# Edge network of a two-layer graph kernel: rectifier shared by ScalarE and VectorE for one second product, sums added earlier, first edge product moved ahead

### What does this kernel compute?

```python
def _mlp2(v, W1, b1, W2, b2):
    h = jax.nn.leaky_relu(v @ W1 + b1, negative_slope=0.1)
    return h @ W2 + b2

# layer 0, x (3125, 64), 103125 edges sorted by dst, edge_attr (103125, 32)
x_t = _mlp2(x, W1n, b1n, W2n, b2n)            # 64 -> 128 -> 64
e_t = _mlp2(edge_attr, W1e, b1e, W2e, b2e)    # 32 -> 64 -> 64
msgs = x_t[src] * e_t * dp_scale
aggregated = jax.ops.segment_sum(msgs, dst, num_segments=3125)
x = layernorm(x + layernorm_affine(x + aggregated * res_w))
# layer 1, the same edges: mean of neighbours, one linear layer
h_N = segment_sum(x[src], dst) / jnp.maximum(deg, 1.0)[:, None]
x = layernorm(x + concatenate([x, h_N], axis=1) @ W.T + b)
```

### Which lines change?

ScalarE writes one piece, 0.1·(z+b), for each group (`sloped`), and DVE makes the rectifier whole, max(z+b, 0.1·(z+b)), with one operation on the PSUM tile (`leaky`); the second product of the edge network has two matmuls instead of four. PE runs `hidden` of group g+2 ahead of `edge_rows` of group g+1. DVE adds the sums of a group directly behind the one-hots of the next, makes the rectifier of group g+2 there, and then goes on to the masks and node stages; the counts are added last, as before. The matmuls that run on a tile of ones before the first loads land go from 4 to 8, and 4 more are run between the first two hidden products of the nodes and the third.

```diff
--- before.py
+++ after.py
@@ -21,7 +21,8 @@
 SLOTS = 2
 RING = 4
 SPAN = 20
-WARM = 4
+WARM = 8
+KEEP = 4
 WINDOW = 448
 PAD_DST = 1 << 14
 RUN = 128
@@ -149,7 +150,7 @@
         base_i = shared[D:D + 1, 0:GROUPS].bitcast(I32)
         ident = sb("ident", [P, P])
         cols = sb("cols", [P, 64])
-        b1e_sb, b1e_up, b1e_lo, scl, eps_sb, zero_col, unused = (cols[:, i:i + 1] for i in range(7))
+        b1e_sb, spare, b1e_lo, scl, eps_sb, zero_col, unused = (cols[:, i:i + 1] for i in range(7))
         rw_bc = cols[:, 8:10]
         flags = cols[:, 10:11].bitcast(I32)
         iota_s = cols[:, 16:16 + SPAN]
@@ -227,7 +228,7 @@
         idx = lb("idx", [P, RING, TILES], I32)
         keyf = lb("keyf", [P, SLOTS, 2 * TILES])
         ea = lb("ea", [P, RING, P])
-        hT = lb("hT", [P, SLOTS, 2, 2, P])
+        hT = lb("hT", [P, SLOTS, 2, P])
         xg = lb("xg", [P, RING, TILES, ROW])
         msg = lb("msg", [P, SLOTS, TILES, MC])
         oh_key = lb("oh_key", [P, SLOTS, TILES, KEYS], BF16)
@@ -281,6 +282,7 @@
         ea_landed = [sem(f"ea_landed{j}") for j in range(RING)]
         gathered = [sem(f"gathered{j}") for j in range(RING)]
         h_done = sem("h_done")
+        sloped_done = sem("sloped_done")
         leaky_done = sem("leaky_done")
         et_done = sem("et_done")
         msgs_done = sem("msgs_done")
@@ -453,6 +455,9 @@
         def row_of(v, n):
             return v.rearrange("(a d) -> a d", a=1).to_broadcast([P, n])
 
+        def hidden_of(s):
+            return ps_h[s].rearrange("p (a e) -> p a e", a=2)
+
         def natural(table):
             return table[:, :].rearrange("(b p) d -> p b d", p=P)
 
@@ -704,14 +709,11 @@
                 act.dma_start(g_src[:, :], src_cols).then_inc(g_loaded[layer], 16)
                 act.dma_start(g_dst_i[:, :], dst_cols).then_inc(g_loaded[layer], 16)
 
-            def leaky(g, s):
+            def sloped(g, s):
                 act.wait_ge(h_done, g + 1)
 
                 wait_from(act, et_done, g - 1)
-                z = ps_h[s].rearrange("p (a e) -> p a e", a=2)
-                nc.scalar.activation(hT[:, s, 0, :, :], z, ACT.Relu, bias=b1e_up[:, 0:1], scale=1.0 - SLOPE)
-                nc.scalar.activation(hT[:, s, 1, :, :], z, ACT.Identity, bias=b1e_lo[:, 0:1],
-                                     scale=SLOPE).then_inc(leaky_done, 1)
+                nc.scalar.activation(hT[:, s, :, :], hidden_of(s), ACT.Identity, bias=b1e_lo[:, 0:1], scale=SLOPE).then_inc(sloped_done, 1)
 
             def square(count, y, to):
 
@@ -760,9 +762,9 @@
                 part_one(n)
                 part_two(n)
 
-            act.wait_ge(bias_ready, 3)
+            act.wait_ge(bias_ready, 2)
             for g in range(SLOTS):
-                leaky(g, g)
+                sloped(g, g)
             act.wait_ge(flag_made, 1)
             fast0 = nc.scalar.value_load(flags[0:1, 0:1], min_val=0, max_val=1)
             with act.If(fast0 == 1):
@@ -777,7 +779,7 @@
                 def ahead(g, j, turn):
                     if exists(g + SLOTS):
                         copy_keys(g + SLOTS, j % SLOTS)
-                        leaky(g + SLOTS, j % SLOTS)
+                        sloped(g + SLOTS, j % SLOTS)
                     for c in clear_at(g):
                         if (c + 1) * P > MC0:
                             act.wait_ge(near_done, LAST_JOB[DRAWN[FIXED_LAST]] + 1)
@@ -842,8 +844,12 @@
 
             pe.wait_ge(zeroed, 1)
             ones = msg[:, :, :, :].rearrange("p s k c -> p (s k c)")
-            for _ in range(WARM):
-                nc.tensor.matmul(ps[:, 7, 0:2 * P], ones[:, 0:P], ones[:, 0:2 * P], start=True, stop=True)
+
+            def warm(count):
+                for _ in range(count):
+                    nc.tensor.matmul(ps[:, 7, 0:2 * P], ones[:, 0:P], ones[:, 0:2 * P], start=True, stop=True)
+
+            warm(WARM)
 
             def node_hidden(c):
                 b0, nb = CHUNKS[c]
@@ -865,6 +871,7 @@
             pe.wait_ge(first_loaded, 16 * 2)
             node_hidden(0)
             node_hidden(1)
+            warm(KEEP)
             pe.wait_ge(second_loaded, 16)
             for c in range(2, CH + 2, 2):
                 for d in range(c, min(c + 2, CH)):
@@ -874,7 +881,7 @@
             pe.wait_ge(node_sum, CH)
             pe.wait_ge(consts, CONSTS)
             pe.wait_ge(zeroed, 1)
-            pe.wait_ge(bias_ready, 4)
+            pe.wait_ge(bias_ready, 3)
 
             def hidden(g, j, turn):
                 sl = j % SLOTS
@@ -893,9 +900,7 @@
                 nc.tensor.matmul(ps_e[sl], ones_row[:, :], b2e_rows.rearrange("a k d -> a (k d)"), start=True, stop=False)
                 pe.wait_ge(leaky_done, g + 1)
                 for a in range(2):
-                    for part in range(2):
-                        mm = nc.tensor.matmul(ps_e[sl][:, a * P:(a + 1) * P], hT[:, sl, part, a, :], w2e_bd[:, :],
-                                              start=False, stop=(a == 1 and part == 1))
+                    mm = nc.tensor.matmul(ps_e[sl][:, a * P:(a + 1) * P], hT[:, sl, a, :], w2e_bd[:, :], start=False, stop=(a == 1))
                 mm.then_inc(et_done, 1)
 
             def adjacency(g, j, turn):
@@ -1003,10 +1008,10 @@
                 def step(g, j, turn):
 
                     sl, nx = j % SLOTS, (j + 1) % SLOTS
+                    if exists(g + 2):
+                        hidden(g + 2, (j + 2) % RING, turn + (j + 2) // RING)
                     if exists(g + 1):
                         edge_rows(g + 1, nx, True)
-                    if exists(g + 2):
-                        hidden(g + 2, (j + 2) % RING, turn + (j + 2) // RING)
                     if last_of(g):
                         adjacency(g, j, turn)
                         sums(g, sl)
@@ -1141,7 +1146,6 @@
             tiles = "p (g k) -> p g k"
             dve.wait_ge(consts, CONSTS)
             nc.vector.tensor_scalar(b1e_lo[:, :], b1e_sb[:, :], SLOPE, None, ALU.mult).then_inc(bias_ready, 1)
-            nc.vector.tensor_scalar(b1e_up[:, :], b1e_sb[:, :], 1.0 - SLOPE, None, ALU.mult).then_inc(bias_ready, 1)
 
             dve.wait_ge(idents, 2)
             link(nc.vector.tensor_copy(b2e_hi[:, :, :], b2e_sb[:, :, :]))
@@ -1160,6 +1164,14 @@
                 ins = nc.vector.tensor_tensor(table_part(2, upper)[0], rows, mid, ALU.subtract)
             ins.then_inc(table_parts, 1)
 
+            def leaky(g, s):
+
+                dve.wait_ge(sloped_done, g + 1)
+                h = hT[:, s, :, :]
+                nc.vector.scalar_tensor_tensor(out=h, in0=hidden_of(s), scalar=b1e_sb[:, 0:1], in1=h, op0=ALU.add, op1=ALU.max).then_inc(leaky_done, 1)
+
+            for g in range(SLOTS):
+                leaky(g, g)
             dve.wait_ge(dst_loaded, 16)
             dve.wait_ge(span_back, 32)
             link(nc.vector.tensor_tensor(kv[:, :, REL, :], dst_i[:, :].rearrange(tiles, k=TILES),
@@ -1256,15 +1268,6 @@
                 win = A[:, :, bass.ds(base, SPAN)]
                 nc.vector.tensor_tensor(win, ps_a.rearrange("p (b s) -> p b s", s=SPAN), win, ALU.add).then_inc(a_added, 1)
 
-            def add_windows(g, sl):
-                base = dve.value_load(base_i[0:1, bass.ds(g, 1)], min_val=0, max_val=N - 1)
-                if last_of(g):
-                    add_counts(g, base)
-                    add_sums(g, sl, base)
-                else:
-                    add_sums(g, sl, base)
-                    add_counts(g, base)
-
             def g_window_sums(layer, g, sl):
                 dve.wait_ge(g_key_ready[layer], g + 1)
                 for w in range(NWIN):
@@ -1427,6 +1430,11 @@
                         one_hots(g + 1, (j + 1) % SLOTS)
                     if isinstance(g, int) and g == 0:
                         dve.wait_ge(a_zero, 3)
+                    base = dve.value_load(base_i[0:1, bass.ds(g, 1)], min_val=0, max_val=N - 1)
+                    if not last_of(g):
+                        add_sums(g, j % SLOTS, base)
+                    if exists(g + SLOTS):
+                        leaky(g + SLOTS, j % SLOTS)
                     for z, c in CLEARS:
                         if isinstance(g, int) and g == z + 2:
                             dve.wait_ge(a_zero, 3 + c - CLEARED + 1)
@@ -1458,7 +1466,9 @@
                         spread(n, 1)
                     for n in stage_of(g, 5):
                         x1_scaled(n)
-                    add_windows(g, j % SLOTS)
+                    add_counts(g, base)
+                    if last_of(g):
+                        add_sums(g, j % SLOTS, base)
 
                 walk(dve, step)
                 dve.wait_ge(a_added, GROUPS)
```

### Where does the old version spend its time?

How to read it: one execution, slowest core, us unless ns; L and a number is a source line. 1 busy time by engine, 2 the same in 40 slices (tenths; PEclk the granted TensorE clock), 3 DMA queues, 4 the chain that set the end, 5 groups by cost and what they waited for, 6 DMA issues and landing times.

```text
span 1002.6 us, 26156 instructions
## 1 busy us (share of the span) xinstructions
PE 889.7 (89%) x8897; PEld 716.7 (71%) x8897; DVE 732.5 (73%) x2599; ACT 258.1 (26%) x757; POOL 728.2 (73%) x746
## 2 busy tenths in 40 slices
PE   6789797989997989979898999879999989998896
PEld 4567585768776777858676887767887868776675
DVE  5776867686875778675878687686868886866765
ACT  3221321222231313231222222222212231222214
POOL 3777777776777777777777677777777777777760
PEclk9879999979999999998999999998999999999998
DMA  7332332322232323232232243232323223222221
GB/s 172 78 78 68 75 77 70 85 63 72 62 78 67 84 67 81 68 76 68 75 84 69 73 118 81 68 79 67 74 65 82 70 76 81 59 75 67 69 53 37
DMA packets 118443, 75.43 MB, mean 75 GB/s; under 512 B 78165, under 2 KB 105941, under 8 KB 118309
## 3 DMA queue, kind: packets, MB, share of 16 engines
q0 software_dynamic: 23488, 48.15, 18.3%
q1 hardware_dynamic: 91333, 24.26, 10.6%
q10 hardware_dynamic: 3488, 1.31, 0.5%
HBM read 69.97 MB, written 2.44 MB: 72 GB/s over the span
## 4 chain that ended last, share of the span: by engine, by line
PE 59%; POOL 12%; DVE 12%; issue 10%; DMA 4%; DVEq 1%; ACT 1%; POOLq 0%; SPq 0%
PE ps L979 15%; PE ps L897 14%; POOL xg L601 12%; PE ps L912 11%; PE ps L919 6%; PE ps L885 6%; PE ps L963 4%; DVE oh_key L1242 3%; PE ps L893 3%; DVE A L1215 2%; DMA xg<-xt_table,idx 2%; DVE msg L1198 1%; ACT fin_sq L730 1%; PE ps L861 1%; DMA w1n_sb<-W1n_two 1%
## 5 line engine op out<-in xcount | busy, mean ns | idle before, releaser
L601 POOL DMA_INDIRECT xg<-xt_table,idx x734 | 722.1, 984 | 243.6 <-issue 208.7
L712 ACT ACTIVATE hT<-ps,cols 128x256 f32<-128x256 f32 x202 | 95.6, 473 | 636.0 <-PE ps L885 631.9
L1242 DVE TENSOR_SCALAR oh_key<-iota_k,keyf 128x500 bf16<-128x500 f16 x808 | 245.5, 365 | 1.2 <-ACT keyf L696 1.2
L897 PE MATMUL ps<-w2e_bd,hT 128*128 128x128 f32 x1616 | 243.9, 296 | 0.0
L897 PEld LDWEIGHTS ps<-w2e_bd,hT 128*128 128x128 f32 x1616 | 204.3, 199 | 26.0 <-issue 2.0
L912 PE MATMUL ps<-oh_key,xg 128*128 128x500 bf16 x736 | 190.7, 382 | 1.0 <-DVE A L1257 1.0
L1257 DVE TENSOR_TENSOR A<-ps,A 128x500 f32 x202 | 136.2, 674 | 69.3 <-PE ps L912 67.1
L979 PE MATMUL ps<-A 128*128 128x192 bf16 x1800 | 169.1, 254 | 8.3 <-DVE A L1215 8.2
L979 PEld LDWEIGHTS ps<-A 128*128 128x128 bf16 x1800 | 155.8, 101 | 26.1 <-DVE A L1215 15.0
L919 PEld LDWEIGHTS ps<-oh_rel,msg 128*65 128x65 f32 x1616 | 126.6, 145 | 20.7 <-DVE msg L1198 20.5
L919 PE MATMUL ps<-oh_rel,msg 128*65 128x20 f32 x1616 | 126.3, 214 | 16.9 <-DVE msg L1198 16.8
(11 more groups left out here) (109 smaller groups left out, 411.8 us busy)
## 6 DMA issues: line engine op xcount, KB each, us to landing
ea<-ea_t SPq DMA_DIRECT2D x202, 64.0 KB
xg<-xt_table,idx POOLq DMA_INDIRECT x734
A<-src_rows SPq DMA_DIRECT2D x18, 256.0 KB
idx<-src_cols SPq DMA_DIRECT2D x202, 2.0 KB
xt_table<-ident_h ACTq DMA_DIRECT2D x1, 800.0 KB, 11.0
xt_table<-xt_sb SPq DMA_DIRECT2D x6, 128.0 KB, 2.0
A<-A SPq DMA_DIRECT2D x2, 384.0 KB
out<-acc SPq DMA_DIRECT2D x5, 128.0 KB
```

Of the source, the lines that this page charges most:

```text
L601: nc.gpsimd.indirect_dma_start(out=rows[:, j, k, :], out_offset=None, in_=table[:, :], in_offset=bass.IndirectOffsetOnAxis(ap=index[:, j, ...
L712: nc.scalar.activation(hT[:, s, 0, :, :], z, ACT.Relu, bias=b1e_up[:, 0:1], scale=1.0 - SLOPE)
L897: mm = nc.tensor.matmul(ps_e[sl][:, a * P:(a + 1) * P], hT[:, sl, part, a, :], w2e_bd[:, :], start=False, stop=(a == 1 and part == 1))
L1242: nc.vector.tensor_scalar(oh_key[:, sl, k, :], iota_k[:, 0:KEYS], kf[:, KEY, k:k + 1], None, ALU.is_equal)
```

### What were the times without the change?

| | us |
|---|---|
| median of 3 runs | 1013.08 |
| lowest, highest | 1008.29, 1014.81 |
| profiled execution | 1004.45 |
| its span | 1002.6 |

### What happened to the run time?

Slower: a run takes 2.9% more time than it did.

The changed kernel took 1041.61 us (median of 4 runs, 1038.89 to 1045.25), the kernel before 1010.68 us (4 runs, 1006.51 to 1014.81). The ratio is 1.029, with a 95% interval of 1.025 to 1.034: slower by 3%, where a gain was forecast. The profiled execution of the changed kernel took 1045.25 us, its span is 1043.5 us.

The account below looks back on a forecast made before the run. GpSimd's gathers were taken to bound the kernel: 15 us of waits gained, 1 us lost at the start, near 14 us off a median of 1013, about 999; 998 us was predicted, between 985 and 1011.

Parts of the forecast that it names:

- GpSimd's gathers set the pace, and not PE, which is busy for 90% of the walk.: Walk over the groups: 734 gathers on GpSimd set the pace, about 5.07 us a group; PE is busy 854.7 of 950 us.
- The change doesn't touch the gathers, so their sum of 931 us stays.: GpSimd in the walk: 722 us busy plus 208.7 us of "issue" stay; only 20 us of waits can be won.
- GpSimd's waits fall by 15 us.: Stretches with draws, where PE falls behind: three quarters of GpSimd's 20 us of waits go, 15 us gained.
- 808 products fewer, at 296 ns each, take 120 us off PE.: Second products on PE: 808 of 1616 go, 120 us of PE time, 0.6 us a group, mostly widening PE's waits.
- DVE gets 84 us more, which still leaves it under GpSimd's time.: DVE in the walk: 202 more operations, about 84 us, raise it from 704 to about 788 us, below GpSimd's 931.
- The start is 1 us later, the tail stays.: Both ends: more matmuls may delay the first gather 1 us; the 31 us tail behind the last gather stays.
- The strongest way to the other side: DVE is late and GpSimd waits 30 us more, 1028 us.: DVE waits mid-step, GpSimd waits 0.15 us more a group: 30 us lost against 15 gained, about 1028; slower given 0.08.

### Why was the prediction wrong?

The main cause: bursts of comparisons on DVE held up GpSimd's gathers, those that make the masks above all. In the steps with masks, 73 of 90 bursts overlapped a gather of more than 1.1 us, and 19 before. The gathers' busy time went from 722.1 to 765.7 us, +43.6 us, while the span grew by 40.9 us; shorter waits gave a little back. With two reductions of about equal length in place of nearly all masks the changed kernel took 1004.1 us and not 1041.6, and the kernel before 991.2 us and not 1010.7. By this comparison the masks account for 18 of the 31 us between the two kernels.

The rest is in the gathers too. In the original kernels, gathers that overlap one-hots and no masks went from 2.8 to 13.2 us above the 944 ns of an undisturbed one. That the one-hots hold them up is read from the traces, and no run took the one-hots out.

The change brought the bursts there by moving DVE's work. It put the sums and the new rectifier operation between the one-hots and the masks, so that a burst starts 0.70 us behind the start of the last one-hot operation (median of 90), and 0.15 us before. With the rectifier moved behind the masks, and no work changed, the kernel took 1019.8 us. This delay alone doesn't tell how many gathers are hit, though: a kernel before with a reduction of 0.66 us ahead of the masks had a delay of 0.74 us and 32 bursts hit, the changed kernel with the rectifier left on ScalarE 0.31 us and 49. What counts is where the burst falls against the gather, and no run shows what sets that.

The prediction's steps:

- *GpSimd's gathers set the pace, and not PE, which is busy for 90% of the walk.* Right. The changed kernel saved 808 matmul instructions and got slower; with as many put back it took 1044.5 us (one run), which is no shorter.
- *The change doesn't touch the gathers, so their sum of 931 us stays.* This is the step that failed. Busy time and "issue" went from 930.8 to 975.4 us, with the same 734 gathers and a median that stayed at 944 ns. The page before showed a mean of 984 ns above that median; over 734 gathers the difference is 29 us, time lost beside other work, and a change of DVE's order moved it to 73 us. The prediction took the sum as a constant of the gathers.
- *GpSimd's waits fall by 15 us.* They fell by 6.5 us, from 20.0 to 13.5. Right in direction, mis-sized, and small beside the 43.6 us.
- *808 products fewer, at 296 ns each, take 120 us off PE.* The product doesn't give that: 808 times 296 ns is 239 us. 120 us is half of the 243.9 us for which PE was busy with these products, as neighbouring ones overlap. Their busy time fell by 87.1 us, to 156.8 us, and PE's as a whole by 11.9 us only, from 889.7 to 877.8. PE idled more, the granted clock fell from 0.956 to 0.892, and what was left ran longer: a first edge product took 310 ns, and 285 ns before. It cost nothing that the end shows: with the matmuls put back the clock was 0.948 and the time about the same.
- *DVE gets 84 us more, which still leaves it under GpSimd's time.* The new operation took 469 ns, 94.8 us in all, and DVE is busy for 792.4 us. As a load that was harmless: with the masks replaced by reductions, DVE was busy for 784.7 us and the kernel 37.5 us faster. What did harm was where it stands in DVE's order: moved behind the masks it cost 22 us less. The other parts of the change, with the rectifier left on ScalarE, took 1.4% more than the kernel before by themselves.
- *The start is 1 us later, the tail stays.* The first gather started 0.8 us later, and the tail grew by 1.8 us.
- *The strongest way to the other side: DVE is late and GpSimd waits 30 us more, 1028 us.* The side came true, the way did not: GpSimd's waits for PE and DVE became shorter.

How the collision looks: an undisturbed gather takes 0.94 us, a burst of five masks 1.08 us. A gather that starts 0.37 us into a burst takes 1.53 us and ends 0.82 us after the burst does. Where a burst starts 0.36 us after the gather and ends 1.44 us after it, the gather takes 1.56 us and ends 0.12 us behind the burst. Of the 73 bursts that overlap a long gather in the changed kernel, 45 had it end 0.82 us behind them and 23 had it end 0.12 us behind. When the gather starts inside the burst, 0.38 us is the limit: those that started 0.05 to 0.38 us into a burst took 1.52 us or more, the longer the earlier (1.86 us at 0.05), and those from 0.39 us on took 1.05 us at the most.

DVE can lose instead. In 21 steps of the kernel before a burst started 0.38 to 0.41 us after a gather; the second mask then took 0.46 us and not 0.28, and the gather 0.94 us. Twice it started 0.26 us after; there the third mask took 0.40 us and the gather 0.95 us. Between 0.36 us (the gather waits) and 0.38 us (DVE waits) lie a few hundredths of a microsecond.

The Trainium skill, SBUF — State Buffer, section "Who interferes with whom", states that DVE and GpSimd share one pair of SBUF ports, that operations such as `tensor_scalar` in a two-port mode take it as an exclusive lock, and that a reduction does not. Its section "A bandwidth-pool intuition that's wrong (but worth ruling out)" tells of a DMA issued by GpSimd that is blocked until about 115 ns after DVE's end, because GpSimd can't write the descriptors. The trace agrees for the gather that started 0.36 us ahead of the burst and ended 0.12 us behind it, and for the 0.94 us beside a reduction. A gather that started inside a burst and was held ended 0.82 us behind it, not 0.12. The port itself, and the mode in which the masks ran, are seen in no trace.

Open: which property of the reductions frees the gathers (the operation, their one written column or their number, two and not five) was not taken apart. Without nearly all masks the changed kernel is still 13 us slower than the kernel before with the same edit (1004.1 against 991.2 us). Its gathers are busy for 20 us more, 12.5 us of it in gathers that overlap one-hots and neither masks nor reductions, but no run isolates that. And the early sums, PE's order and the warm-up cost 1.4% (0.6 to 2.2) with the rectifier left on ScalarE; which of the three was not tried.

### What carries over to other kernels?

Where GpSimd's indirect DMAs set the pace, look at mean against median of one: a mean above the median can be time that other engines take from it, 29 us here before the change, and a change to DVE's order can raise it. Before adding or moving a DVE operation, list which gathers lie beside DVE's back-to-back SBUF to SBUF comparisons, and where in the gather they begin; then try the new operation behind such a burst and not ahead of it. That brought 22 us back here, and the kernel was still 1% slower than before. A kind of operation that leaves the gathers alone would do more, if one can make the same result: the reductions tried here make no masks. Work saved on PE is worth what the pacing engine waited for it, here 20 us at the most.

### What did the runs show of the hardware?

- A burst of five DVE comparisons back to back can hold a gather until its last operation has ended, and not only for one of them: the gather took 1.53 or 1.56 us against 0.94, and ended 0.82 or 0.12 us behind the burst.
- Four one-hot comparisons did the same: the gather took 1.44 us and ended 0.12 us behind the fourth.
- A reduction of 0.66 us a step, whose result nobody reads, made the kernel before 2.7% slower when it stood ahead of the masks.
- PE's busy time is a poor measure of its work: 792 matmul instructions fewer (8897, then 8105; the longer warm-up adds 16) took 1.3% off it, while its granted clock fell from 0.956 to 0.892.
